# GpSimd's product with C starts after VectorE's two-operand work, and the last pixel reordering moves to ScalarE and GpSimd

**Profiler page.** One profiled execution on the slowest core, in us unless ns is written; L12 is line 12 of the kernel. 1 busy time (PEld: TensorE's weight loads), 2 busy tenths in 40 slices (PEclk: granted clock), 3 DMA queues, 4 the chain that ended last, 5 costly groups with the idle time before them and its releaser, 6 DMA issues.

```text
span 409.9 us, 4726 instructions; the slowest of 8 cores (404.9 to 409.9 us)
## 1 busy us (share of the span) xinstructions
PE 293.5 (72%) x1482; PEld 117.1 (29%) x1482; DVE 305.7 (75%) x539; ACT 215.0 (52%) x451; POOL 191.0 (47%) x150
## 2 busy tenths in 40 slices
PE   1899985779484764874775787367793799958884
PEld 1433321221010110110111121011153557845562
DVE  3323150599999999999999989999844856737784
ACT  1115264664575583465374363252551878837691
POOL 1000000059864964874777377465730456424460
PEclk9999698865886996888689599665996588966999
DMA  7787716005133423420340034000296006920101
GB/s 179 152 54 76 182 57 128 1 13 131 49 51 54 116 73 64 104 78 8 75 110 1 11 82 100 2 1 0 52 180 115 0 22 141 157 33 2 38 4 38
DMA packets 17402, 28.02 MB, mean 68 GB/s; under 512 B 2878, under 2 KB 10256, under 8 KB 17378
## 3 DMA queue, kind: packets, MB, share of 16 engines
q1 hardware_dynamic: 16402, 26.54, 32.6%
q10 hardware_dynamic: 976, 1.18, 1.1%
HBM read 16.56 MB, written 5.93 MB: 55 GB/s over the span
## 4 chain that ended last, share of the span: by engine, by line
DVE 31%; PE 28%; issue 19%; DMA 11%; ACT 4%; ACTq 2%; SPq 2%; POOL 1%; DVEq 0%
DVE hs L1457 11%; PE psum L896 7%; DVE hs L1450 6%; DMA parts_scratch<-parts 6%; DVE arena L1425 3%; PE psum L1068 3%; PE psum L988 2%; PE psum L1091 2%; PE psum L971 2%; PE psum L1025 2%; PE psum L958 2%; PE psum L1050 2%; DMA qk_st<-parts_scratch 2%; ACTq L1226 2%; DVE stack L1503 1%
## 5 line engine op out<-in xcount | busy, mean ns | idle before, releaser
L1566 POOL TENSOR_TENSOR hs<-hs,arena 128x1024 f32<-128x1024 f32 x47 | 116.9, 2489 | 149.4 <-DVE hs L1457 149.1
L1457 DVE TENSOR_TENSOR_SCAN hs<-psum,hs 128x1024 f32<-128x1024 f32 x48 | 109.2, 2276 | 0.0
L1104 ACT ACTIVATE psum<-psum,a_col 128x1024 f32<-128x1024 f32 x48 | 52.1, 1086 | 79.4 <-PE psum L971 79.2
L1450 DVE TENSOR_TENSOR hs<-psum,arena 128x1024 f32<-128x1024 f32 x48 | 58.1, 1210 | 4.9 <-PE psum L958 4.9
L958 PE MATMUL psum<-stack,pick_dt 96*128 96x512 bf16 x96 | 36.6, 471 | 33.8 <-DVE hs L1450 33.6
L1593 POOL TENSOR_TENSOR stack<-stack,rden 128x384 f32<-128x384 f32 (+4 forms) x50 | 35.2, 707 | 51.1 <-DVE rden L1510 51.1
L971 PE MATMUL psum<-stack,pick_dt 96*128 96x512 bf16 x96 | 35.2, 454 | 28.4 <-DVE hs L1457 28.4
L1104 ACT ACTIVATE stack<-stack,mx 128x192 f32<-128x192 f32 (+4 forms) x100 | 41.2, 414 | 19.1 <-DVE mx L1503 19.0
L896 PE MATMUL psum<-early 96*96 96x512 f32 x72 | 40.2, 705 | 1.9 <-DVE early L1388 1.9
L1503 DVE CUSTOM_DVE_ANT_0 stack<-psum,bias 128x192 f32<-128x192 f32 (+4 forms) x100 | 27.2, 308 | 15.0 <-PE psum L1050 14.4
L988 PE MATMUL psum<-hs,consts 128*32 128x512 f32 x192 | 35.0, 792 | 1.9 <-DVE hs L1461 0.9
(11 more groups left out here) (156 smaller groups left out, 480.3 us busy)
## 6 DMA issues: line engine op xcount, KB each, us to landing
arena<-bc_scratch SPq DMA_DIRECT2D x10, 512.0 KB
stack<-part SPq DMA_DIRECT2D x20, 192.0 KB, 3.2
xn<-xseq SPq DMA_DIRECT2D x5, 512.0 KB, 6.8
parts_scratch<-parts SPq DMA_DIRECT2D x12, 192.0 KB, 4.7
qk_st<-parts_scratch SPq DMA_DIRECT2D x12, 192.0 KB, 5.4
hs<-parts_scratch SPq DMA_DIRECT2D x12, 192.0 KB, 5.5
xin<-in_x SPq DMA_DIRECT2D x2, 384.0 KB, 8.2
stack<-part ACTq DMA_DIRECT2D x4, 192.0 KB, 5.1
```

Source lines behind the costliest of these rows:

```text
L1104: return nc.scalar.activation(out, in_, func, **k)
L1450: tt(hs[:, T % RING, :], dx_ps, bc[:, v, 0, :], ALU.mult).then_inc(u_done, 1)
L1457: nc.vector.tensor_tensor_scan(state, dt_ps[T % 2], state, 0.0, ALU.mult, ALU.add).then_inc(scan_done, 1)
L1566: tt(state, state, bc[:, v, 1, :], ALU.mult).then_inc(hc_done, 1)
```

**Timings so far.**

- time, median of 3: 413.95 us
- profiled execution: its time / its span (slowest core): 411.73 us / 409.9 us
- busy: VectorE / TensorE / ScalarE / GpSimd: 305.7 / 293.5 / 215.0 / 191.0 us
- VectorE scan L1457, 48 of them: 109.2 us, mean 2276 ns
- VectorE product with B L1450, 48 of them: 58.1 us, mean 1210 ns
- GpSimd product with C L1566, 47 of them: 116.9 us, mean 2489 ns; 149.4 us idle before it
- chain that ended last, by engine: VectorE 31%, TensorE 28%, issue 19%, DMA 11%, ScalarE 4%
- share of L1425 (in `sp_fix`) in that chain: 3%
- mean granted TensorE clock, dies 0 / 1: 0.827 / 0.826

**Task.**

```python
def step(h, inp):
    dt_t, B_t, C_t, x_t = inp
    dA = jnp.exp(dt_t[..., None] * A)
    h = dA * h + (dt_t * x_t)[..., None] * B_t[:, None, :]
    y = jnp.einsum('bds,bs->bd', h, C_t)
    return (h, y)
...
x = x + _L0_conv_ref(_gn(x), ...)   # conv, LayerNorm, scan in 3 directions, projection
x = x + _L1_conv_ref(_gn(x), ...)   # qkv, 3 windowed attention branches, projection
```

**Modification.** Ahead of some of its products GpSimd waits for a semaphore of VectorE: `after_dve()` names, by tile number, the piece of VectorE's work after which the product starts. In each preparation of a unit these are the softplus (`dt`), dt*x, the remainder (`rest`) and the last part (`lo`); for image 0 also the residual sum (`x1`, tile 39) and the group means (`gv`, tile 40): 21 tiles in all. The last third of image 0's reordering for branch 2 goes from VectorE to ScalarE, and all three thirds of image 1's go from VectorE to GpSimd.

```diff
+def after_dve():
+    out = {}
+    for n in range(1, UNITS):
+        base = -1 if n == 1 else TILES * (n - 1)
+        for lag, name in enumerate(("dt", "dtx", "rest", None, "lo")):
+            if name and base + lag >= 0:
+                out[base + lag] = name, n
+    out[39], out[40] = ("x1", 0), ("gv", 0)
+    return out
+AFTER_DVE = after_dve()
...
         def by_pool(item):
             if item[0] == "order":
-                return item[1] == 0 and item[3] < 2
+                return item[3] < 2 or item[1] > 0
...
-                m = ops.tensor_scalar(xg[:, 2, at:at + a * b].rearrange("p (h w) -> p h w", h=a), v, sm(I, 19), sm(I, 20), ALU.mult, ALU.add)
+                dst = xg[:, 2, at:at + a * b].rearrange("p (h w) -> p h w", h=a)
+                if ops:
+                    m = ops.tensor_scalar(dst, v, sm(I, 19), sm(I, 20), ALU.mult, ALU.add)
+                else:
+                    m = nc.scalar.activation(dst, v, ACT.Identity, scale=sm(I, 19), bias=sm(I, 20))
...
# scalar engine
+                elif name == "order" and item[2] == 2 and not by_pool(item):
+                    order2(act, None, *item[1::2])
...
# vector engine
-                elif name == "order" and item[2] == 2 and not by_pool(item):
-                    order2(dve, nc.vector, *item[1::2])
...
# GpSimd, ahead of the product with C
                     pool.wait_ge(scan_done, T + 1)
+                    if T in AFTER_DVE:
+                        part_name, n = AFTER_DVE[T]
+                        if part_name == "x1":
+                            pool.wait_ge(x1_ready, 2)
+                        elif part_name == "gv":
+                            pool.wait_ge(a_gv_done, 1)
+                        elif part_name == "lo":
+                            pool.wait_ge(lo_done, 2 * (n + 1))
+                        else:
+                            pool.wait_ge({"dt": dt_done, "dtx": dtx_done, "rest": rest_done[0]}[part_name], n + 1)
                     state = hs[:, T % RING, :]
                     tt(state, state, bc[:, v, 1, :], ALU.mult).then_inc(hc_done, 1)
```

**Effect.** Faster: a run takes 3.2% less time than it did.

The kernel takes 399.44 us (median of 4 runs, 398.94 to 400.6) where the one before takes 413.83 us (4 runs): 14.4 us less. The ratio of the runs is 0.968, 95% interval 0.9646 to 0.9713; the quotient of the two medians, 0.965, lies inside that interval. The profiled execution took 398.94 us, the span of its slowest core is 397.2 us. That core is number 7; before, it was number 5.

What follows compares the result with a forecast made beforehand. VectorE was taken to set the pace from about 110 to 290 us, with the other engines waiting for its scans. Savings of 14.8 us less 0.8 us given back: 413.95 - 14.8 + 0.8 = 400.0 us, range 396.5 to 404.5.

Steps and rivals of the forecast that it cites:

- ending with the product: VectorE's two-operand step L1425 at 155.80 ends when GpSimd's product with C does; the two seem to exclude each other.
- The softplus step would lose its stall: L1425 on VectorE: four of six executions fall from 2.71 to 0.68 us once the product waits, 8.1 us.
- The same cure at image 0's residual sum and group means: Residual sum 2.36 us against 0.68, saving 1.7 us; group means' L1315 2.19 against 0.16, saving 2.0 us.
- Starting the product about 2 us later costs nothing: GpSimd idles several microseconds before its next product and TensorE sums a product three tiles later; no cost.
- the 21 waits might have held back GpSimd's queue: Rival: late TensorE sums stall VectorE; 0.75 us per wait, 15.8 us, kernel ends at 415 us; slower: chance 0.03.
- Moving image 0's last third of the reordering to ScalarE: 3.69 us leaves VectorE for idle ScalarE; counted as 3 us because query/key matmuls follow closely.
- Moving image 1's nine steps to GpSimd: Nine reorderings, 4.5 us in all, leave VectorE; GpSimd's shares wait behind them, so counted as zero.
- 0.8 us given back in waits for TensorE: Waits for TensorE that were hidden before would show, adding 0.8 us to the time.

**Why the prediction was right, and which of its terms were off.**

The main cause, shown: a VectorE instruction that reads two operands from SBUF, and comes while GpSimd runs an instruction on SBUF data, stands still at least until that ends, and in the scans (the stretch from the first scan to the last) VectorE sets the pace. With GpSimd's 21 waits and nothing else the kernel took 402.5 us (ratio 0.972), and the scans were 12.1 us shorter at the median of the cores. In the kernel before, the softplus step that takes 0.68 us alone took 2.71 us in four of six executions; the one at 155.80 us ended 0.56 us after GpSimd's product, so it ran once that was over (the prediction read it as ending with the product). The Trainium skill says the same ("SBUF — State Buffer", sections "Who interferes with whom" and "SBUF: two separate sides"): a VectorE instruction with two SBUF inputs contends with a GpSimd instruction that reads SBUF, and whichever starts first holds the shared ports for all of its instruction. The trace agrees for these four steps, at 2.71 us against 0.68.

- *The softplus step would lose its stall in four preparations of a unit, 4 x 2.03 = 8.1 us.* Right. After the change all six executions take 0.68 to 0.69 us. With these four waits alone the kernel took 405.2 us, 8.7 us less, and VectorE was busy in the scans for 8.1 us less.
- *The same cure at image 0's residual sum and group means, 1.7 + 2.0 us.* Right: 2.36 us fell to 0.69 and 2.19 us to 0.15. With all 21 waits VectorE was busy for 3.4 us less than with the four, of 3.7 counted.
- *Starting the product about 2 us later costs nothing, though the 21 waits might have held back GpSimd's queue and made VectorE stall for a free buffer.* Right: on core 7 VectorE waited in the scans only for TensorE's PSUM, as before, 3.1 us in all against 5.0.
- *Moving image 0's last third of the reordering to ScalarE, counted at 3 us of 3.69.* Too small a size. Two kernels that differ by this move only took 402.5 and 398.8 us, and VectorE was busy in the scans for 186.49 and 182.75 us: the whole 3.7 us. The third was that long because its first step stood beside GpSimd's instructions (3.17 us; the median of all twelve such steps is 0.42). On ScalarE the three steps take 1.37 us, and ScalarE's next wait for TensorE is still 3.12 us long on core 7, so it had the time.
- *Moving image 1's nine steps to GpSimd, counted as zero.* Not contradicted: with them back on VectorE the kernel took 398.8 us and the attention pairs 90.2 us, against 399.4 and 89.8.
- *0.8 us given back in waits for TensorE.* This step failed: no idle time was given back. VectorE's idle time in the scans fell from 5.0 to 3.9 us at the median of the cores (5.1 to 2.8 on core 7; it rose on three of the eight). Over all seven kernels this median lies between 3.5 and 5.1 us, so a fall of this size is not clear of chance. TensorE's granted clock in the scans was 0.76 before and 0.81 after on core 7, and its busy time for the same 493 matmuls fell from 140.9 to 135.5 us; whether the clock or the order of the work moved the idle time was not tried.

At the median of the cores the scans lost 16.3 us (202.9 to 186.6) where 14.0 were forecast (14.8 us of VectorE's work less the 0.8 us given back): 15.3 us of VectorE's busy time and about 1 us of its idle time. The time fell by 14.4 us only, as it is that of the slowest core, which in the four runs after was core 7, 2, 4 and 6 and ended 3.7 to 6.3 us behind the median core. In the 20 runs of the kernel before that were made beside the experiments that lag was 1.0 to 8.5 us. So that the forecast of 400.0 us met 399.4 us this closely is in part luck.

In the profiled execution after, core 7 was slowest because it began its scans at 87.3 us, the other seven at 81.2 to 82.9. Its trace shows most of why: 16 matmuls ahead of the scans (L939) took 6.85 us there at a granted clock of 0.52, about TensorE's lower level of 1.2 GHz, against 3.65 us on core 6 at 0.99, the upper level of 2.4 GHz; on both cores TensorE had run at 1.00 in the 12 us before and had then stood idle for 1.39 us. The first input also took 6.56 us to arrive there, against 4.62 on core 6. The two make 5.1 of the 5.4 us by which core 7 began after core 6. What set the clock is open, but it is not the change: in the kernel with the product in two halves and no wait, these matmuls took 6.79 us on core 3, which began its scans at 85.9 us.

Six of the waits do the work. Without the 15 for dt*x, the remainder and the last part the kernel took 399.9 us, VectorE was as busy in the scans (182.6 us against 182.7), and those steps took 0.67 us each: they begin before GpSimd's product does.

**What to carry to other kernels.**

Where VectorE sets the pace, look in its timeline for a two-operand SBUF step, or a tiny one, that takes several times what its siblings take; if it ends with a GpSimd instruction, or about one free duration after it, start that instruction after the step, as long as its own reader leaves it a few microseconds. Here holding it back was the cure (402.5 us with the waits alone, of 413.9), cutting it in two was not (413.5 us, of 413.3). A step that starts just ahead of GpSimd needs no wait, so it pays to count the stalls in the trace before placing one.

**What was not expected of the hardware.**

It seems that a waiting VectorE step can be passed over more than once. L1405, a two-operand step of 0.66 us, took 7.40 us in the kernel before. VectorE and then GpSimd around it:

```profile
100.65 7.40 DVE L1405 TENSOR_TENSOR early<-early,sq 96x512 f32<-96x512 f32 x1
...
101.23 4.64 POOL L1566 TENSOR_TENSOR hs<-hs,arena 128x1024 f32<-128x1024 f32 x2
105.83 1.67 POOL L1545 TENSOR_TENSOR bias<-qk_st,bias 128x192 f32<-128x192 f32 x3
107.46 0.97 POOL L1547 TENSOR_TENSOR bias<-qk_st,bias 128x160 f32<-128x160 f32 x1
```

A bias sum (L1551, 0.38 us from 100.89), two products and three bias sums began and ended while it stood, one behind the other with no gap; it came in beside the next sum, which took 0.97 us where its siblings take 0.52. That GpSimd holds L1405 is read from this timeline; no run moved what stands beside it. With a product split into two instructions VectorE came in at the first boundary: its step took 1.64 us instead of 2.72. By the Trainium skill's rule ("SBUF — State Buffer", section "SBUF: two separate sides") the one that starts first holds the shared ports for its whole instruction. By that rule L1405 would have waited for one instruction; here the measurement decides. What chooses at a boundary is open: L1405 took 7.4 to 7.5 us on four of the 8 cores before and 9.8 to 9.9 on the other four; after, it was five and three. The change left this stall alone, and at up to 9.2 us it is longer than the four that were cured together.

A step of one element per partition (L1315, 96x1) waited as long as a large one, 2.19 us; and so did a step with a single SBUF tensor and per-partition scalars (L703, up to 3.17 us: it began at 277.05 beside GpSimd's own reorderings, which ended at 277.82, and came in only after the next product, which ended at 280.14).
